# Carrying a trip's last two heads into the next one, and picking row numbers with short fused instructions

## The chip, the core and the metric

The kernel runs on one core of a Trainium2 chip. The metric is the time of one execution on the device, in microseconds (us). The core has five engines that each follow a program of their own, in order, and wait for one another by semaphores: PE (TensorE, matrix multiplication), DVE (VectorE), ACT (ScalarE), POOL (GpSimd) and SP (SyncE, which here only issues DMAs).

## The reference, cut to what matters

The reference is a small vision transformer for 64 images: patches of 16 by 16 pixels give 197 tokens of width 64 for each image (196 patches and a class token); then come attention with 16 heads and rotary positions, a feed-forward layer with 8 routed experts and a shared one, linear attention with a gate, and, last, a memory layer with 8 heads. The two edits below lie in the memory layer. For each token and head it takes the 16 best of 64 scores on either side, the 16 best of the pairs of these, and sums 16 rows of a table of 4096 rows per head with softmax weights:

```python
scores, idx = jax.lax.top_k(sim, PK_TOPK)            # 16 of 64, on both sides
index = (idx0[..., :, None] + idx1[..., None, :]).reshape(b, n, HEADS, PK_TOPK * PK_TOPK)
score = (scores[0][..., :, None] + scores[1][..., None, :]).reshape(b, n, HEADS, PK_TOPK * PK_TOPK)
final_scores, pk_idx = jax.lax.top_k(score, FINAL_TOPK)
final_indices = jnp.take_along_axis(index, pk_idx, axis=-1)
final_scores = jax.nn.softmax(final_scores, axis=-1)
...
k = jnp.einsum('bnhk,bnhkd->bnhd', kv_scores, keys_table[ind])
v = jnp.einsum('bnhk,bnhkd->bnhd', kv_scores, values_table[ind])
```

An attention over the tokens of each image with these k and v ends the model.

## The kernel before

The 64 images go through the first three layers in 32 pairs (`pair`). Their tokens are then cut into 99 tiles of 128 rows for the memory layer, and the last attention (`reader`) goes by images again. All three kinds of work are interleaved by `schedule`, which every engine runs with functions of its own (lines 99 to 160). A trip is three tiles; a tile is 32 ticks. In each tick every engine does one step of the images (`pair`, 96 steps in a trip), one of the preparation of the next tile (`front`), one of the reader (96 steps in a trip, two images), and its share of `dense`. There are 33 trips: 0 and 1 without a reader, in a loop; 2 to 30 with all three kinds of work, in a loop; 31 and 32 without images.

One of the 8 heads is computed by matrix products over its whole part of the table (`dense`, lines 748 to 762, 999 and 1452). The other seven (`NG`) are gathered. Their path in a tile:

- `front` on DVE finds the scores' best places (lines 1341 to 1400). `placef` then says which of `NC` = 50 candidate pairs was chosen, for 7 heads with 16 choices each. To turn a place into a row number, the kernel compares all 50 candidates with it (line 1408, into `onehot`), multiplies by the candidates' row numbers `pairs` (line 1412) and adds up (line 1413). It does this for two heads at a time and the last alone, so in four rounds of three instructions; a round takes two of the tick steps. Line 1416 writes `rows_at` and lets POOL go on.
- `head` on POOL issues 16 gather DMAs for one head (line 1099), into one of three buffers `G`. It first waits until ACT has scaled what was in that buffer, and at a tile's first head also for `rows_at`. Heads are called at ticks 0, 5, 10, 14, 19, 23 and 28 of a tile.
- `scale` on ACT multiplies the 16 gathered pieces of a head by their weights (line 1019). The schedule places it in the three ticks after the call of the next head.
- `total` on DVE adds the 16 pieces up into `kv_sum` (line 1469), when the head after the next is called. For a tile's last head, SP's `total` then writes `kv_sum` out to `kv_rows` (line 468).

At the end of a trip the last two heads are finished at once: `total` of the last but one, all 16 steps of `scale` of the last, and its `total`. Only then does an engine begin the next trip. The reader of a trip reads `kv_rows` of tiles that are done: SP waits for `kv_out` and loads `r_h`, `r_x` and `r_kv` (line 476) in tick 0; PE waits for these loads in its tick 1 (line 792).

The line numbers here and in the rows are those of the kernel before.

Of the kernel before, what the change touches and what calls it, by code (L numbers as in the profile page):

```python
# [8 lines left out]
ALU = mybir.AluOpType  # L9
ACT = mybir.ActivationFunctionType  # L10
AX = mybir.AxisListType
# [11 lines left out]
HV, NK, TOPK = 8, 64, 16  # L23
# [54 lines left out]
FRONT_STEPS = 156  # L78
FRONT_REST = 5
# [15 lines left out]
QUIET = 5  # L95
RING = 2
# [3 lines left out]
def run(gen, steps):  # L100

    for _ in range(steps if gen else 0):
        next(gen)


def share(k, steps, ticks):

    return (k + 1) * steps // ticks - k * steps // ticks if k >= 0 else 0


def schedule(eng, pair, front, dense, head, scale, total, reader):
# [11 lines left out]
    def trip(i, images, ahead, read):  # L123

        last = scaled = scaling = None
        for b in range(TRIP):
            t, nxt = TRIP * i + b, ahead(b)
            keys = dense(t, b, nxt is not None)
            for k in range(TICKS):
# [5 lines left out]
                run(read, 1)  # L135
# [10 lines left out]
        total(*scaled)  # L146
        run(scale(*last), TOPK)
        total(*last)

    def full_trip(i, read):  # L150
        trip(i, pair(i + 1), lambda b: front(TRIP * i + b + 1, (b + 1) % TRIP, i), read)

    PAIRS = B // 2
    with eng.Fori(0, 2) as i:
        full_trip(i, None)
    with eng.Fori(0, PAIRS - 3) as r:
        full_trip(r + 2, reader(r, TRIP * (r + 2)))
    for i in range(PAIRS - 1, NTILES // TRIP):
        trip(i, None, lambda b: front(TRIP * i + b + 1, (b + 1) % TRIP, None) if TRIP * i + b + 1 < NTILES else None, reader(i - 2, TRIP * i))
    run(reader(PAIRS - 1, NTILES), 2 * READS)  # L160


def tower(nc, c, h3_rows, xn4_rows, kv_rows, dense_rows, out):
# [18 lines left out]
    with ExitStack() as ctx:  # L182
# [208 lines left out]
        with nc.Block() as block:  # L391
# [724 lines left out]
            def _(dve):  # L1116
# [214 lines left out]
                def front(t, b, i):  # L1331
# [72 lines left out]
                    for g0 in range(0, NG, HG):  # L1404
                        nh = min(HG, NG - g0)
                        gh = slice(g0, g0 + nh)
                        one = onehot[:, 0:nh]
                        own.step(nc.vector.tensor_tensor(one.rearrange("p h k c -> p (h k) c"), iota[:].unsqueeze(1).to_broadcast([TILE, nh * TOPK, NC]),
                                                         placef[:, gh, :].rearrange("p h k -> p (h k)").unsqueeze(2).to_broadcast([TILE, nh * TOPK, NC]), ALU.is_equal))
                        yield  # L1410
                        own.wait()
                        own.link(nc.vector.tensor_tensor(one, one, pairs[:, 1, ND + g0:ND + g0 + nh, :].unsqueeze(2).to_broadcast([TILE, nh, TOPK, NC]), ALU.mult))
                        own.step(nc.vector.tensor_reduce(rowf[:, gh, :], one, AX.X, ALU.add))
                        yield
                        own.wait()
# [189 lines left out]
```

How the kernel before makes its waits and increments, by code:

```python
def wait_apart(eng, sem, value, met):  # L36
    value = value if isinstance(value, int) else eng.to_reg(value)
    eng.wait_ge(*met)
    eng.wait_ge(sem, value)
# [12 lines left out]
    def wait(self, met=None):  # L55
        if met:
            wait_apart(self.eng, self.sem, self.base + self.n, met)
        else:
            self.eng.wait_ge(self.sem, self.base + self.n)
# [332 lines left out]
            @block.sync  # L392
# [7 lines left out]
                for dst, name in ((wpkT, "wpkT"), (keysT, "keysT"), (offs[:], "offs"), (iota[:], "iota"),  # L400
                                  (r_wq[:], "wq_mem"), (r_wo[:], "wo_mem"), (masks_in[:, 0, :], "causal0"), (masks_in[:, 1, :], "causal1")):
                    sp.dma_start(dst, c[name]).then_inc(consts_in, 16)
                for q in range(ND * CHUNKS // GROUP):
                    sp.dma_start(dense_rows[q].rearrange("p (c d) -> p c d", c=GROUP), c["table"][q * GROUP * TILE:(q + 1) * GROUP * TILE, :].rearrange("(c p) d -> p c d", c=GROUP)).then_inc(copied, 16)
                sp.wait_ge(consts_in, CONSTS)
                sp.wait_ge(setup, SETUP)
                sp.wait_ge(copied, 16 * ND * CHUNKS // GROUP)
# [7 lines left out]
                def pair(i):  # L415
# [6 lines left out]
                            yield  # L422
                        sp.wait_ge(S["xn4"], i * 2 + u + 1)
                        for src, dst in ((h[u], h3_rows), (xn[u], xn4_rows)):
# [58 lines left out]
                schedule(sp, pair, front, dense, head, scale, total, reader)
                sp.wait_ge(r_out, 32 * B)
                for u in range(2):
```

## Time and profile before

| | us |
|---|---|
| median of 3 runs | 16016.99 |
| lowest and highest of the runs | 16003.01 and 16017.46 |
| the profiled execution | 15986.38 |
| its span, from the first instruction to the last | 15984.6 |

| engine | busy us | share of the span |
|---|---|---|
| PE | 11799.9 | 74% |
| POOL | 11293.7 | 71% |
| DVE | 9507.4 | 59% |
| ACT | 8139.4 | 51% |

The granted clock of TensorE was 0.631 of full speed in the mean. No engine is busy all the time. The profile has a page that sums the span up, and the trace behind it can be asked for stretches: groups of instructions by line, who waited for whom, and the instructions in order of time. In a row of the timeline stand the start, the duration, the engine, the line, the operation, what it writes and reads, and, in brackets, how long the engine had been idle before it and what ended that. `issue` means that it waited for nothing that the profile shows.

### The profile page before, as it was taken

Reading aid. Unit: us, or ns where it says so; the run is one execution under the profiler, and the core shown is the slowest. Engines: PE = TensorE matmul, PEld = TensorE weight load, DVE = VectorE, ACT = ScalarE, POOL = GpSimd, SP = SyncE. Lnnn points to the kernel's source line nnn. Section 1 sums busy time; section 2 is a strip of 40 time slices with the busy share of each in tenths; the row PEclk is TensorE's granted clock in tenths of the full one; section 3 lists DMA queues with packets and bytes.
Section 4 is the critical chain, followed back from the end, with each engine's and each line's share of the span. In section 5 each row is a group of like instructions: output and inputs, shape, how many; then the busy total and the mean of one; then the engine's idle time right before and its main releaser. Section 6 shows DMA issues by size and latency. Waiting matters only on the chain. (4 is left out here: it accounts for less than half of the span.)

```text
span 15984.6 us, 238759 instructions
## 1 busy us (share of the span) xinstructions
PE 11799.9 (74%) x63618; PEld 9959.9 (62%) x63618; DVE 9507.4 (59%) x35131; ACT 8139.4 (51%) x24928; POOL 11293.7 (71%) x11093
## 2 busy tenths in 40 slices
PE   6777777778777777777777777777777777777644
PEld 5666666666666666666666666666666666666533
DVE  4666666666565656665656656566666565666542
ACT  2555555555555555555555555555545555555432
POOL 1777777777777777777777777777777777777774
PEclk6666666666666666656666666666666665665555
DMA  1222222222222222222222222222222222222221
GB/s 40 72 69 76 72 70 71 72 74 68 73 72 69 72 73 69 73 72 69 72 73 69 74 72 72 69 72 75 67 73 71 69 73 73 69 73 71 74 74 45
DMA packets 599282, 1121.81 MB, mean 70 GB/s; under 512 B 279137, under 2 KB 284595, under 8 KB 597654
## 3 DMA queue, kind: packets, MB, share of 16 engines
q0 software_dynamic: 354816, 727.37, 18.1%
q1 hardware_dynamic: 242966, 377.42, 7.8%
q8 instruction: 577, 9.45, 0.3%
q14 instruction: 923, 7.56, 0.2%
HBM read 1042.37 MB, written 63.72 MB: 69 GB/s over the span
## 5 line engine op out<-in xcount | busy, mean ns | idle before, releaser
L1099 POOL DMA_INDIRECT G<-in_table,rows_at x11088 | 11293.4, 1019 | 4522.5 <-issue 3305.2
L1019 ACT ACTIVATE GW<-G,weight 128x128 f32<-128x128 f32 x11088 | 3643.3, 490 | 775.8 <-DMA G<-in_table,rows_at 416.0
L1452 DVE SCALAR_TENSOR_TENSOR E<-ps_d,E 128x256 f32<-128x256 f32 x1584 | 667.5, 421 | 2727.5 <-ACT E L999 2718.8
L748 PE MATMUL ps_a<-T,E 128*128 128x128 f32 x6336 | 1630.3, 404 | 339.5 <-DVE E L1452 334.2
L1469 DVE TENSOR_REDUCE kv_sum<-GW 128x128 f32<-128x2048 f32 x693 | 1577.3, 2276 | 455.2 <-ACT GW L1019 455.2
L748 PEld LDWEIGHTS ps_a<-T,E 128*128 128x128 f32 x6336 | 1321.4, 290 | 538.3 <-issue 519.4
L760 PE MATMUL ps_d<-sT,c_pick 128*128 128x128 f32 x6336 | 1480.9, 379 | 16.3 <-ACT sims L982 16.3
L911 ACT ACTIVATE P_hid<-ps,nb,rq 99x99 f32<-99x99 f32 (+1 forms) x2048 | 948.5, 476 | 815.8 <-DVE nb L1210 793.1
L760 PEld LDWEIGHTS ps_d<-sT,c_pick 128*128 128x128 f32 x6336 | 1328.7, 291 | 47.7 <-issue 47.7
L594 PE MATMUL ps<-v,PT 99*99 99x64 f32 x6144 | 823.7, 290 | 362.6 <-DVE O L1219 362.6
L594 PEld LDWEIGHTS ps<-v,PT 99*99 99x99 f32 x6144 | 772.0, 209 | 389.6 <-DVE O L1219 389.2
L516 PE MATMUL ps<-c_ident,xn 99*64 99x99 f32 x384 | 96.4, 354 | 1216.3 <-DVE xn L1158 1216.3
L650 PE MATMUL ps<-xT,c_wqq_w 64*128 64x198 f32 x2304 | 872.1, 533 | 110.2 <-ACT P_hid L944 110.0
L641 PEld LDWEIGHTS ps<-c_w,P_hid 128*99 128x99 f32 x4608 | 727.8, 257 | 350.4 <-issue 180.0
L641 PE MATMUL ps<-c_w,P_hid 128*99 128x64 f32 x4608 | 818.6, 351 | 159.5 <-ACT P_hid L944 159.5
L547 PE MATMUL ps<-xT,c_wqq_w 64*128 64x198 f32 x2048 | 827.3, 555 | 0.0
L516 PEld LDWEIGHTS ps<-c_ident,xn 99*64 99x64 f32 x384 | 34.7, 138 | 1251.1 <-issue 1251.1
L570 PE MATMUL ps<-kT,qr_late 128*99 128x99 f32 (+1 forms) x4096 | 805.3, 341 | 0.0
L1037 ACT ACTIVATE r_kT<-ps_r 64x396 f32<-64x396 f32 x256 | 126.5, 494 | 1299.3 <-PE ps_r L808 1299.3
L539 PEld LDWEIGHTS ps<-ones,qsq_OT 64*99 64x99 f32 x4096 | 699.3, 275 | 113.2 <-issue 101.6
L650 PEld LDWEIGHTS ps<-xT,c_wqq_w 64*128 64x128 f32 x2304 | 630.1, 301 | 200.2 <-ACT P_hid L944 159.7
L539 PE MATMUL ps<-ones,qsq_OT 64*99 64x1 f32 x4096 | 733.5, 299 | 6.1 <-ACT qsq_OT L901 5.9
(220 smaller groups left out, 23866.2 us busy)
## 6 DMA issues: line engine op xcount, KB each, us to landing
T<-dense_rows SPq DMA_DIRECT2D x792, 256.0 KB
G<-in_table,rows_at POOLq DMA_INDIRECT x11088
kv_rows<-kv_sum SPq DMA_DIRECT2D x99, 512.0 KB
r_kv<-kv_rows SPq DMA_DIRECT2D x64, 792.0 KB
pix<-in_pixT SPq DMA_DIRECT2D x66, 594.0 KB, 8.2
xb<-xn_rows SPq DMA_DIRECT2D x99, 32.0 KB
r_h<-h_rows SPq DMA_DIRECT2D x64, 49.5 KB
r_x<-xn_rows SPq DMA_DIRECT2D x64, 49.5 KB
```

Source lines behind the costliest of these rows:

```text
L539: mm = nc.tensor.matmul(ps[0][0:TT, QSS + t * HQ + hh:QSS + t * HQ + hh + 1], qsq[:, hh % (HQ // 2), tok(t)], ones[:], start=True, stop=True)
L547: mm = nc.tensor.matmul(ps[2 + n % 2][:, a * NP:(a + 1) * NP], wqq[:, 2 * n + a, :], xT, start=True, stop=True)
L570: mm = nc.tensor.matmul(bank[0:TT, a * w:(a + 1) * w], qr[:, h0 + a, tok(t)], kT[:, 0:w], start=False, stop=(a == nh - 1))
L594: mm = nc.tensor.matmul(o, PT[n % 2][:, col:col + TT], v[:, s, :], start=(s == 0), stop=(s == t))
L641: mm = nc.tensor.matmul(out, hid[:, e % KEEP, f, tok(t)], k["w2"][:, e, f, :], start=(f == 0), stop=(f == 1))
L650: mm = nc.tensor.matmul(ps[2 + e % 2][:, f * NP:(f + 1) * NP], w1[:, e, f * 128:(f + 1) * 128], xT_moe, start=True, stop=True)
L748: mm = nc.tensor.matmul(ps_a[:, h * 2 * D:(h + 1) * 2 * D], E[(n - 2) % 3][:, a * TILE:(a + 1) * TILE], T[at2 // GROUP % RING][:, at2 % GR ...
L760: mm = nc.tensor.matmul(bank[:, a * TILE:(a + 1) * TILE], pick[:, (at + a) * TILE:(at + a + 1) * TILE], sT[:, h * TILE:(h + 1) * TILE], st ...
L911: e = nc.scalar.activation(P[:, n % KEEP, a * w:(a + 1) * w], ps[2 + n % 2][0:TT, a * w:(a + 1) * w], ACT.Exp, scale=rq[:, t, hh:hh + 1], ...
L1019: ins = nc.scalar.activation(scaled_rows[:, :, j], rows[:, j * 2 * D:(j + 1) * 2 * D], ACT.Copy, scale=weight[b][:, g, j:j + 1])
L1099: pool.indirect_dma_start(G[(b * NG + g) % SLOTS][:, j * 128:(j + 1) * 128], None, c["table"], bass.IndirectOffsetOnAxis(ap=rows_at[b][:, ...
L1469: added = nc.vector.tensor_reduce(kv_sum[:, :, hh, :], scaled_rows.rearrange("p (a d) k -> p a d k", a=2), AX.X, ALU.add)
```

## The change

The last two heads of a trip are no longer finished at its end. `schedule` hands them to the next trip, as it does from tile to tile within a trip: in the next trip's tick 0 comes the `total` of the last but one, in ticks 1 to 3 the `scale` of the last, in tick 5 its `total` and the write to `kv_rows`. After the last trip they are finished as before. Trip 0 has none to take over, so trips 0 and 1 are written out instead of looped. Because `kv_rows` is written later, the reader starts at tick 8 (`LATE`), and its 96 steps are spread over the 88 ticks that are left, so that 8 ticks have two of them.

In `front`, each of the 112 choices of a tile gets one fused instruction over 50 elements that compares, multiplies and accumulates; its result goes to `rowf`. They are cut into 11 pieces, one per tick step, where the twelve long instructions took 8. What follows (`rows_at` and the rest of `front`) comes three ticks later, and `FRONT_REST`, the empty steps at the end, goes from 5 to 2.

```diff
-FRONT_STEPS = 156
-FRONT_REST = 5
+FRONT_STEPS = 256
+FRONT_REST = 2
...
+LATE = 8
+OH_PIECES = 11
...
-    def trip(i, images, ahead, read):
-
-        last = scaled = scaling = None
+    def trip(i, images, ahead, read, carried=True):
+
+        t = TRIP * i - 1
+        scaled, last = ((t, TRIP - 1, HV - 2), (t, TRIP - 1, HV - 1)) if carried else (None, None)
+        scaling = None
...
-                run(read, 1)
+                run(read, share(b * TICKS + k - LATE, 2 * READS, TRIP * TICKS - LATE))
...
-        total(*scaled)
-        run(scale(*last), TOPK)
-        total(*last)
...
-    with eng.Fori(0, 2) as i:
-        full_trip(i, None)
+    full_trip(0, None, False)
+    full_trip(1, None)
...
+    t = NTILES - 1
+    total(t, TRIP - 1, HV - 2)
+    run(scale(t, TRIP - 1, HV - 1), TOPK)
+    total(t, TRIP - 1, HV - 1)
     run(reader(PAIRS - 1, NTILES), 2 * READS)
...
-                    for g0 in range(0, NG, HG):
-                        nh = min(HG, NG - g0)
-                        gh = slice(g0, g0 + nh)
-                        one = onehot[:, 0:nh]
-                        own.step(nc.vector.tensor_tensor(one.rearrange("p h k c -> p (h k) c"), iota[:].unsqueeze(1).to_broadcast([TILE, nh * TOPK, NC]),
-                                                         placef[:, gh, :].rearrange("p h k -> p (h k)").unsqueeze(2).to_broadcast([TILE, nh * TOPK, NC]), ALU.is_equal))
-                        yield
-                        own.wait()
-                        own.link(nc.vector.tensor_tensor(one, one, pairs[:, 1, ND + g0:ND + g0 + nh, :].unsqueeze(2).to_broadcast([TILE, nh, TOPK, NC]), ALU.mult))
-                        own.step(nc.vector.tensor_reduce(rowf[:, gh, :], one, AX.X, ALU.add))
+                    for piece in range(OH_PIECES):
+                        for j in range(piece * NG * TOPK // OH_PIECES, (piece + 1) * NG * TOPK // OH_PIECES):
+                            hh, kk = divmod(j, TOPK)
+                            own.step(nc.vector.scalar_tensor_tensor(out=onehot[:, hh % HG, kk, :], in0=iota[:], scalar=placef[:, hh, kk:kk + 1], in1=pairs[:, 1, ND + hh, :],
+                                                                    op0=ALU.is_equal, op1=ALU.mult, accum_out=rowf[:, hh, kk:kk + 1]))
                         yield
                         own.wait()
```

## Rows read from the trace of the kernel before

**Rows 1.** The page's costliest group: POOL's gathers, busy, mean ns, idle before them.

```profile
L1099 POOL DMA_INDIRECT G<-in_table,rows_at x11088 | 11293.4, 1019 | 4522.5 <-issue 3305.2
```

**Rows 2.** Buffer `G`, trips 2 to 30: what idleness before its instructions waited for.

```profile
  issue: 2898.8, 9431
  ACT GW L1019: 895.7, 272
  DVE kv_sum L1469: 293.5, 167
  DVE rows_at L1416: 4.6, 15
```

**Rows 3.** Timeline of POOL: the fourth and the fifth head of trip 14.

```profile
6944.89 0.95 POOL L1099 DMA_INDIRECT G<-in_table,rows_at  x1 [13.22 <-ACT GW L1019]
...
6970.55 0.94 POOL L1099 DMA_INDIRECT G<-in_table,rows_at  x1 [5.92 <-ACT GW L1019]
```

**Rows 4.** Timeline of SP: the writes that end trips 0, 13 and 14.

```profile
764.85 0.36 SPq L468 DMA_DIRECT2D kv_rows<-kv_sum  x1
...
6896.93 0.36 SPq L468 DMA_DIRECT2D kv_rows<-kv_sum  x1
...
7368.49 0.36 SPq L468 DMA_DIRECT2D kv_rows<-kv_sum  x1
```

**Rows 5.** Timeline of all engines from the end of trip 13 into trip 14.

```profile
6887.70 4.21 PE L523 MATMUL ps<-c_patch_w,pix 128*99 128x64 f32 x24
6889.38 4.88 ACT L1019 ACTIVATE GW<-G,weight 128x128 f32<-128x128 f32 x16 [2.41 <-DVE kv_sum L1469]
6894.30 2.29 DVE L1469 TENSOR_REDUCE kv_sum<-GW 128x128 f32<-128x2048 f32 x1 [5.01 <-ACT GW L1019]
...
6897.39 0.29 DVE L1167 TENSOR_TENSOR h<-ps,c_embed_add 99x128 f32<-99x128 f32 x1 [0.80 <-issue]
...
6903.69 0.39 PE L713 MATMUL ps_d<-c_ident,xb 128*64 128x128 f32 x1 [3.48 <-DMA xb<-xn_rows]
...
6909.87 0.51 PE L792 MATMUL ps_r<-c_ident,r_x 99*64 99x99 f32 x2 [5.79 <-DMA r_kv<-kv_rows]
```

**Rows 6.** Timeline of ACT: first scaling of trip 1 (no reader) and of trip 14.

```profile
787.11 1.66 ACT L1019 ACTIVATE GW<-G,weight 128x128 f32<-128x128 f32 x5
...
6931.86 1.67 ACT L1019 ACTIVATE GW<-G,weight 128x128 f32<-128x128 f32 x5
```

**Rows 7.** Windows: length, busy PE, PEld, DVE, ACT, POOL; granted clock, DMA share, GB/s.

```profile
6872.00:7343.00 471.00, 363.24 (x1971) 307.07 (x1972) 290.08 (x1074) 251.65 (x768) 342.79 (x337) 0.63 0.27 72
...
6985.00:7027.00 42.00, 32.85 (x216) 30.50 (x217) 35.08 (x59) 24.49 (x87) 32.10 (x29) 0.76 0.24 63
```

**Rows 8.** Groups of DVE in trip 14: one of the three long kinds.

```profile
L1412 DVE TENSOR_TENSOR sims<-sims,pairs 128x1600 f32<-128x1600 f32 (+1 forms) x12 | 19.3, 1608 | 0.0
```

**Rows 9.** Timeline of DVE: the start of one tick with long instructions.

```profile
6995.78 0.42 DVE L1452 SCALAR_TENSOR_TENSOR E<-ps_d,E 128x256 f32<-128x256 f32 x1 [2.84 <-ACT E L999]
...
6997.63 1.81 DVE L1412 TENSOR_TENSOR sims<-sims,pairs 128x1600 f32<-128x1600 f32 x1
6999.48 1.82 DVE L1413 TENSOR_REDUCE rowf<-sims 128x32 f32<-128x1600 f32 x1
```

**Rows 10.** Timeline of DVE: short instructions, with two per-partition scalars and in pairs.

```profile
7108.81 0.48 DVE L1157 TENSOR_SCALAR g<-xn,mv,rstd 99x64 f32<-99x64 f32 x1
7109.03 0.30 DVE L1158 TENSOR_SCALAR g<-xn,mv,rstd 99x64 f32<-99x64 f32 x1
...
7121.14 0.07 DVE L1384 MATCH_VALUE_LOAD place<-best,pairs 128x8 f32 x1
7121.19 0.20 DVE L1384 FIND_INDEX8 place<-best,pairs 128x8 uint32<-128x50 f32 x1
7121.31 0.07 DVE L1384 MATCH_VALUE_LOAD place<-best,pairs 128x8 f32 x1
```

**Rows 11.** Timeline of POOL: a gather issued beside DVE's line 1412.

```profile
6998.38 1.88 POOL L1099 DMA_INDIRECT G<-in_table,rows_at  x1 [0.30 <-issue]
```

More of the change, by code:

```diff
@@ L145, in trip, with full_trip @@
                     run(scaling, share(off - 1, TOPK, 3))
-        total(*scaled)
-        run(scale(*last), TOPK)
-        total(*last)
-    def full_trip(i, read):
-        trip(i, pair(i + 1), lambda b: front(TRIP * i + b + 1, (b + 1) % TRIP, i), read)
+    def full_trip(i, read, carried=True):
+        trip(i, pair(i + 1), lambda b: front(TRIP * i + b + 1, (b + 1) % TRIP, i), read, carried)
     PAIRS = B // 2
-    with eng.Fori(0, 2) as i:
-        full_trip(i, None)
+    full_trip(0, None, False)
+    full_trip(1, None)
     with eng.Fori(0, PAIRS - 3) as r:
```

## Prediction, made before the changed kernel was run

> **What bounds the kernel now.** The page comes first, and it points at POOL: its 11,088 gathers take 1.019 us each and leave 0.30 us between them [rows 1]. That is 1.32 us a gather, 442 us for the 336 of a trip and 14,600 us in all, nine tenths of the span. The second view is that of the waits on buffer `G`, which is where POOL and ACT meet. In trips 2 to 30 POOL waited 895.7 us for ACT's scaling, while the list has no DMA in it: ACT never waited for a gather to land [rows 2]. So in these 29 trips POOL is not the bound. It runs ahead, fills its three buffers and waits, most of all for the first scaling of a trip [rows 3]. What sets the pace is the chain of ticks through PE, DVE and ACT. Third, the timeline of SP gives a trip's length, 7368.49 - 6896.93 = 471.6 us [rows 4]. POOL's 442 us lie below it: a trip can lose some 29 us before POOL stops it. The windows show what the ticks are made of: in trip 14 PE was busy 363 of 471 us and DVE 290, but in a stretch of the row numbers (1408 to 1413) DVE was busy 35.1 of 42 us [rows 7]. There DVE is nearly the bound, elsewhere it has room.
>
> **The edge between trips, taken away.** I read it in the timeline [rows 5]. PE has the pixels' product ready at 6887.70 + 4.21 = 6891.9, but DVE takes it at 6897.39, since it first waits for 16 scalings (4.88 us) and adds them up (2.29 us). Without these it could start at 6891.9: -5.5 us. SP stood behind the same sum, so `xb` came late and PE waited 3.5 us: -3.5. PE then waited 5.8 us for `r_kv`, whose load needs the write of 6896.93. With the change that write is issued at tick 5 and PE's wait stands in tick 9. Four ticks of 471.6 / 96 = 4.9 us are 20 us, and write plus load took 6909.87 - 6896.93 = 12.9 us [rows 5], so it is hidden: -5.8. Sum -14.8 us.
>
> **What takes its place.** The two totals (2 x 2.3 us) stand now in ticks 0 and 5, ahead of DVE's next step. Within a trip the same totals stand in every fourth or fifth tick. I count two thirds: +3. The 4.9 us of scaling lie in ticks 1 to 3, where ACT waits for PE anyway: 0 (cover gone, 4.9). On SP the write to `kv_rows` moves past the first two loads of `T`, `xb` and the pixels, which then come earlier, and ahead of the reader's loads, which wait for it in any case. By the code SP's next load of `T` comes some ticks after the reader's loads, so nothing urgent is queued behind that wait.
>
> **The reader.** It loses ticks 0 to 7. Its cost at the start is visible: from the write to the first scaling it is 787.11 - 764.85 = 22.3 us without a reader and 6931.86 - 6896.93 = 34.9 with one [rows 4, 6], so 12.6 us, of which 5.8 are the wait above. The other 6.8 are work that moves to later ticks at the same price. New are eight ticks with two steps. By the code, six of these pairs hold an empty step. Two make PE wait out a round through DVE and ACT, about 1.5 us each: +3 (bounds 0 and 8 x 2 = 16). The edge and the reader together: -14.8 + 3 + 3 = -8.8 us a trip, bounds -15 and +4.
>
> **The fused instructions.** Removed are twelve long ones a tile. Line 1412 has 19.3 us a trip [rows 8], lines 1408 and 1413 have the same, so 57.9 us a trip, 19.3 a tile. Added are 112 over 50 elements, and the trace has none like them: two tensors, a per-partition scalar and a sum. Its nearest rows [rows 10]: the search over 50 elements starts 0.12 us before the next instruction (7121.19 to 7121.31), and the small load ahead of it takes 0.05 (7121.14 to 7121.19). An instruction with two per-partition scalars over 64 elements stands 0.22 us before the next, 0.09 more than 50 to 64 elements would need alone, so one scalar costs about 0.05. If reading out the sum is a second short instruction, as the load is, a choice costs 0.12 + 0.05 + 0.07 = 0.24 us. Lower bound 0.12 (nothing for scalar and sum), upper bound 0.35 (0.20 for the search's whole duration without overlap, plus 0.05 and 0.10). At 0.24 a tile needs 112 x 0.24 = 26.9 us, 7.6 more than now; the bounds are 13.4 and 39.
>
> The Trainium skill ("VectorE: DVE Perf Modes", on two Vector instructions with no wait between them) says that an operation which also writes out its accumulator is two instructions, the main one and an accumulator read; no run here shows it yet. Were it one only, the sum would lose the 0.07 and a tile would need 19 us. The same page (on the errata) says that short instructions pay a fixed cost each and asks for 512 elements or more, which speaks against this change; the trace agrees in kind, with 0.12 us for 50 elements where a rate of 1600 in 1.81 us [rows 9] would give 0.06.
>
> How much of the 7.6 us is on the path? Now the work comes in lumps: ticks with 1.8 us, in which DVE then idles 2.84 us for ACT, and ticks with 3.6 us and no idle time [rows 9]. After, eleven ticks have 2.45 us each. A heavy tick gets 1.2 us shorter (three a tile: -3.6), a light one longer within its idle time (+1), the short last pair +0.6, and three more ticks get 2.45 us each, of which I count 55%: +4.0. That is +2.0 a tile, +6 a trip; bounds -16 (at 0.12, all of it gained) and +40 (at 0.35, two thirds of 3 x 19.7).
>
> **POOL.** A long two-tensor instruction of DVE holds POOL up: the gather beside line 1412 took 1.88 us instead of 0.94 [rows 9, 11]. The mean is 1.019, so all holds together cost (1.019 - 0.94) x 112 = 8.8 us a tile, of which I give 3.5 to these lines. With short ones a hold is short. In 29 trips this is worth nothing, since POOL waits there. Trips 0, 1, 31 and 32 are nearer to POOL's pace; with 3.5 us a tile less, nine of their twelve tiles give -30 us. `rows_at` comes three ticks (15 us) later; POOL has its buffers for a tile's first head at tick 26 and the rows at 27 instead of 24, and the data is needed at tick 38, so it costs nothing. The two trips written out instead of looped: 0.
>
> **Sum.** A trip: -8.8 + 6 = -2.8 us; 29 trips: -81; the ends: -30. On the profiled execution 15,986 - 111 = 15,875 us. It lay 31 us under the median of the runs (16,017), so against these: 15,906 us. Its own range, with 3 us a trip either way, is 15,800 to 16,000.
>
> **Rivals.**
>
> 1. Cheap instructions. The sum's read-out costs nothing visible and a choice takes 0.18 us, 20.2 us a tile. Heavy ticks shrink by 1.8 us and the three added ticks cost half of theirs: -2 a tile, -6 a trip. With -8.8: -14.8 x 29 - 30 = -459, so 15,558 us. For it: the loads at 0.05 us overlap well. Against it: a per-partition scalar costs something already, and so does a load.
>
> 2. DVE becomes the bound of eleven ticks (the other side). A choice takes 0.30 us or more: 33.6 us a tile, 14.3 more, of which half is exposed because DVE was busy 35 of 42 us in this stretch before [rows 7]: +7 a tile, +21 a trip. With -8.8: +12.2 x 29 - 30 = +324, so 16,341 us. It decides from about 0.26 us a choice, where the edge's 8.8 us are used up. For it: DVE's busy share. The mechanism in this kernel would be that a fused instruction reads two f32 tensors and sums as well, so that its 50 elements are paid twice, 50 x 1.81 / 1600 = 0.06 us more [rows 9], which is 0.24 + 0.06 = 0.30 us. The Trainium skill has this as a rule ("Vector Engine (DVE) Microarchitecture Reference", points that are easy to get wrong): this shape with two sources in SBUF that aren't bf16 runs at half throughput. The trace has two f32 tensors at full rate on line 1412, but without a sum, so it neither confirms nor refutes it.
>
> 3. The edge was all. Every tick-side cost is hidden and the trips fall to POOL's pace: (471.6 - 442) x 29 + 30 = 888 less, so 15,129 us. For it: POOL's waits of 13.2 and 5.9 us at the trip's start [rows 3] add up to 19 us. Against it: those waits are an effect of the tick chain, not a cause.
>
> 4. The reader's wait only moves: `r_kv` isn't there at tick 9, and PE waits as before. -2.8 + 5.8 = +3 x 29 - 30 = +57, so 16,074 us.
>
> **How the numbers follow.** Forecast 0.40; rival 1 0.20; rival 2 0.22; rival 3 0.08; rival 4 0.10. The predicted time is 15,906 us. A measurement can tell about 0.2% (32 us) from no change. Faster by more: of the forecast 0.30, rivals 1 and 3 0.28, so 0.58. Within: of the forecast 0.08, of rival 4 0.03, so 0.11. Slower: of the forecast 0.02, rival 2 0.22, of rival 4 0.07, so 0.31. For 8 in 10 the range reaches from just under rival 1 to rival 2, 15,530 to 16,340 us; rival 3 and the outer halves of 1 and 2 are left out.
>
> **What would show it.** In the timeline of DVE: the distance from one fused instruction to the next (0.24), and a second instruction for the sum. At the edge: no row of 16 scalings in one piece, DVE's line for `h` right behind the pixels' product, no wait of PE for `r_kv`. DVE's group for the row numbers at 27 us a tile. POOL's wait for ACT at a trip's fourth head near 5 us instead of 13. If ACT comes to wait for gathers in trips 2 to 30, POOL has become the bound and rival 3 is nearer; if DVE has no idle time before its line for `E` in these ticks, rival 2 is.

## The result, and the profile after

The changed kernel takes 15023.35 us, median of 4 runs (14994.58 to 15045.72), against 16017.22 for the kernel before on the same chip (4 runs, 16003.01 to 16021.56): a ratio of 0.938, 95% interval 0.9363 to 0.9397. That is 994 us less where 111 were forecast, and it lies below the range. The lines after `front` have moved: 1019 is now 1024, 1099 is 1104, 792 is 797; 1412 now means the fused instruction, 1452 and 1469 are the same.

The page of the changed kernel, its engines and some of its groups (columns as in [rows 1]):

```profile
span 14992.6 us, 258243 instructions
PE 11727.3 (78%) x63618; PEld 9951.4 (66%) x63618; DVE 9777.2 (65%) x56119; ACT 8048.7 (54%) x24870; POOL 10610.1 (71%) x11093
...
L1104 POOL DMA_INDIRECT G<-in_table,rows_at x11088 | 10609.8, 957 | 4214.4 <-issue 3308.0
...
L1412 DVE SCALAR_TENSOR_TENSOR sims<-iota,placef,pairs 128x50 f32<-128x50 f32 x11088 | 2223.3, 266 | 2.0
L1452 DVE SCALAR_TENSOR_TENSOR E<-ps_d,E 128x256 f32<-128x256 f32 x1584 | 666.2, 421 | 2190.5 <-ACT E L1004 2176.7
...
L1412 DVE DVE_READ_ACCUMULATOR sims<-iota,placef,pairs 128x1 f32 x11088 | 889.6, 80 | 0.0
```

DVE does more (9777 us against 9507) and 21,000 more instructions, and the kernel is faster. PE was busy for 11,727 us against 11,800, in 992 us less span: what has gone is nearly all time in which PE stood. POOL's gather went from 1019 ns [rows 1] to 957.

Timeline of DVE in the changed kernel, one tick with fused instructions, up to its line for `E`:

```profile
6449.43 0.26 DVE L1412 SCALAR_TENSOR_TENSOR sims<-iota,placef,pairs 128x50 f32<-128x50 f32 x1
6449.62 0.07 DVE L1412 DVE_READ_ACCUMULATOR sims<-iota,placef,pairs 128x1 f32 x1
6449.62 0.26 DVE L1412 SCALAR_TENSOR_TENSOR sims<-iota,placef,pairs 128x50 f32<-128x50 f32 x1
...
6451.55 0.08 DVE L1412 DVE_READ_ACCUMULATOR sims<-iota,placef,pairs 128x1 f32 x1
6451.55 0.41 DVE L1452 SCALAR_TENSOR_TENSOR E<-ps_d,E 128x256 f32<-128x256 f32 x1
```

Eleven choices lie between 6449.43 and 6451.55: 0.193 us each. The second instruction, which reads the sum out, starts at the very time of the next choice. It costs nothing visible. A tile needs 112 x 0.193 = 21.6 us, 2.3 more than the 19.3 of before [rows 8], not 7.6.

Timeline of all engines in the changed kernel, from the last ticks of a trip into the next:

```profile
6460.77 3.14 ACT L1024 ACTIVATE GW<-G,weight 128x128 f32<-128x128 f32 x10 [2.09 <-DVE kv_sum L1469]
...
6469.07 1.96 ACT L1024 ACTIVATE GW<-G,weight 128x128 f32<-128x128 f32 x6
...
6470.10 2.93 PE L528 MATMUL ps<-c_patch_w,pix 128*99 128x64 f32 x24
...
6473.16 0.29 DVE L1172 TENSOR_TENSOR h<-ps,c_embed_add 99x128 f32<-99x128 f32 x1 [3.42 <-PE ps L528]
...
6474.12 2.29 DVE L1469 TENSOR_REDUCE kv_sum<-GW 128x128 f32<-128x2048 f32 x1
...
6479.31 0.40 PE L718 MATMUL ps_d<-c_ident,xb 128*64 128x128 f32 x1 [1.74 <-DMA xb<-xn_rows]
```

The pixels' product is ready at 6473.03 and DVE takes it at 6473.16; before, 5.5 us lay between the two [rows 5]. The total now stands in the new trip's tick 0.

The length of a trip, from the timeline of SP, over 24 trips: the 12th and the 84th write to `kv_rows`, of the kernel before,

```profile
2154.23 0.36 SPq L468 DMA_DIRECT2D kv_rows<-kv_sum  x1
...
13533.08 0.36 SPq L468 DMA_DIRECT2D kv_rows<-kv_sum  x1
```

and of the changed one:

```profile
2070.07 0.36 SPq L473 DMA_DIRECT2D kv_rows<-kv_sum  x1
...
12688.67 0.36 SPq L473 DMA_DIRECT2D kv_rows<-kv_sum  x1
```

(13533.08 - 2154.23) / 24 = 474.1 us, and 442.4 after: -31.7 us a trip, 919 us in 29 trips. The other 75 us lie in the four trips outside that loop and at the ends.

A trip can be split further. A window of 10,000 us gives PE's busy share; times the trip's length, that is PE's busy and idle time in a trip. Of the kernel before (columns as in [rows 7]),

```profile
3000.00:13000.00 10000.00, 7644.60 (x41578) 6456.98 (x41576) 6130.53 (x22635) 5309.59 (x16181) 7225.63 (x7084) 0.64 0.27 71
```

and of the changed one:

```profile
3000.00:13000.00 10000.00, 8160.90 (x44524) 6933.97 (x44522) 6744.20 (x38587) 5601.09 (x17293) 7263.78 (x7592) 0.64 0.28 77
```

Before: 0.7645 x 474.1 = 362.4 us busy and 111.7 idle. After: 361.1 busy and 81.4 idle. The number of products in a trip is the same within 0.7% in all kernels here (1962 to 1975). Busy time goes with the granted clock: times the mean clock of its execution it is 226 to 231 us in every kernel of the table. Idle time is what PE waits. This split is used for all the runs. It is that of the profiled executions, which lie up to 50 us from the median of a kernel's runs, so up to 1.7 us a trip.

### The profile page after: what moved, and what is told of

It is laid out like the page before. It is cut to its first block, busy times and chain, and to the rows that moved or that the text cites. A ratio compares the mean times of both kernels' runs of the same rounds, so it can differ in the third digit from the quotient of the medians.

```text
span 14992.6 us, 258243 instructions
## 1 busy us (share of the span) xinstructions
PE 11727.3 (78%) x63618; PEld 9951.4 (66%) x63618; DVE 9777.2 (65%) x56119; ACT 8048.7 (54%) x24870; POOL 10610.1 (71%) x11093
## 4 chain that ended last, share of the span: by engine, by line
PE 37%; DVE 26%; ACT 17%; issue 11%; POOL 8%; DMA 0%; SPq 0%; ACTq 0%; DVEq 0%; POOLq 0%
ACT GW L1024 8%; POOL G L1104 8%; DVE kv_sum L1469 4%; DVE sims L1412 3%; PE ps L552 3%; PE ps_a L753 3%; PE ps L544 3%; PE ps L655 3%; DVE ranks L1350 2%; PE ps_d L765 2%; PE ps L646 2%; ACT P_hid L916 2%; PE ps_d L724 2%; PE ps L599 2%; PE ps L626 2%
## 5 line engine op out<-in xcount | busy, mean ns | idle before, releaser
L1104 POOL DMA_INDIRECT G<-in_table,rows_at x11088 | 10609.8, 957 | 4214.4 <-issue 3308.0
L1412 DVE SCALAR_TENSOR_TENSOR sims<-iota,placef,pairs 128x50 f32<-128x50 f32 x11088 | 2223.3, 266 | 2.0
L765 PE MATMUL ps_d<-sT,c_pick 128*128 128x128 f32 x6336 | 1486.1, 381 | 15.5 <-ACT sims L987 15.5
L655 PE MATMUL ps<-xT,c_wqq_w 64*128 64x198 f32 x2304 | 847.1, 515 | 138.0 <-ACT P_hid L949 138.0
L1412 DVE DVE_READ_ACCUMULATOR sims<-iota,placef,pairs 128x1 f32 x11088 | 889.6, 80 | 0.0
L646 PEld LDWEIGHTS ps<-c_w,P_hid 128*99 128x99 f32 x4608 | 696.4, 249 | 193.6 <-issue 154.3
L552 PE MATMUL ps<-xT,c_wqq_w 64*128 64x198 f32 x2048 | 819.7, 555 | 0.0
L646 PE MATMUL ps<-c_w,P_hid 128*99 128x64 f32 x4608 | 779.4, 341 | 19.5 <-ACT P_hid L949 19.5
L891 ACT ACTIVATE logs<-mv,eps_ln 99x2 f32<-99x2 f32 x320 | 94.5, 295 | 1239.1 <-DVE mv L1157 1236.5
```

Source lines behind the costliest of these rows:

```text
L552: mm = nc.tensor.matmul(ps[2 + n % 2][:, a * NP:(a + 1) * NP], wqq[:, 2 * n + a, :], xT, start=True, stop=True)
L646: mm = nc.tensor.matmul(out, hid[:, e % KEEP, f, tok(t)], k["w2"][:, e, f, :], start=(f == 0), stop=(f == 1))
L655: mm = nc.tensor.matmul(ps[2 + e % 2][:, f * NP:(f + 1) * NP], w1[:, e, f * 128:(f + 1) * 128], xT_moe, start=True, stop=True)
L765: mm = nc.tensor.matmul(bank[:, a * TILE:(a + 1) * TILE], pick[:, (at + a) * TILE:(at + a + 1) * TILE], sT[:, h * TILE:(h + 1) * TILE], st ...
L1104: pool.indirect_dma_start(G[(b * NG + g) % SLOTS][:, j * 128:(j + 1) * 128], None, c["table"], bass.IndirectOffsetOnAxis(ap=rows_at[b][:, ...
L1412: own.step(nc.vector.scalar_tensor_tensor(out=onehot[:, hh % HG, kk, :], in0=iota[:], scalar=placef[:, hh, kk:kk + 1], in1=pairs[:, 1, ND ...
```

## The experiments

All ratios are against the kernel before on the same chip, with the 95% interval.

| kernel | median us | ratio | trip | PE busy | PE idle |
|---|---|---|---|---|---|
| before | 16017 | 1 | 474.1 | 362.4 | 111.7 |
| late_reader_only | 15404.41 | 0.9629 [0.9613, 0.9645] | 454.0 | 364.8 | 89.2 |
| carry_only | 15233.82 | 0.9528 [0.9512, 0.9544] | 447.8 | 365.7 | 82.1 |
| fused_only | 15897.09 | 0.9946 [0.9928, 0.9964] | 471.8 | 356.4 | 115.3 |
| late_fused | 15225.7 | 0.9509 [0.9487, 0.9531] | 452.3 | 363.3 | 88.9 |
| changed | 15023.35 | 0.938 [0.9363, 0.9397] | 442.4 | 361.1 | 81.4 |
| late3_only | 15998.39 | 0.9977 [0.9967, 0.9987] | 474.2 | 369.7 | 104.5 |
| late16_only | 16043.9 | 0.9999 [0.999, 1.0009] | 476.9 | 377.5 | 99.3 |
| after_late6 | 15411.8 | 0.9631 [0.9606, 0.9656] | 456.4 | 369.2 | 87.2 |
| after_late7 | 15191.05 | 0.9492 [0.9475, 0.9509] | 450.7 | 366.2 | 84.4 |
| after_late9 | 15006.4 | 0.9372 [0.9354, 0.9391] | 444.0 | 360.6 | 83.4 |
| after_late10 | 15454.18 | 0.9675 [0.9645, 0.9705] | 458.0 | 364.3 | 93.7 |
| after_late16 | 15630.21 | 0.9747 [0.9731, 0.9763] | 464.7 | 371.0 | 93.7 |
| after_free7 | 15721.07 | 0.9831 [0.9815, 0.9847] | 467.2 | 367.3 | 99.9 |
| pieces8 | 15188.97 | 0.9492 [0.9475, 0.951] | 449.9 | 369.3 | 80.6 |
| pieces12 | 15051.81 | 0.9418 [0.9394, 0.9442] | 443.7 | 360.4 | 83.3 |
| level_long | 15193.29 | 0.9474 [0.9459, 0.949] | 447.9 | 365.9 | 82.1 |
| first_image_late | 15837.72 | 0.9914 [0.9892, 0.9936] | 469.1 | 364.8 | 104.3 |
| second_image_late | 16172.81 | 1.0116 [1.0094, 1.0139] | 480.1 | 370.8 | 109.3 |

**The parts one by one.** carry_only is the changed kernel with the twelve long instructions put back; fused_only is the kernel before with nothing but the fused ones.

```diff
 carry_only, against the changed kernel
-FRONT_STEPS = 256
-FRONT_REST = 2
+FRONT_STEPS = 156
+FRONT_REST = 5
-                    for piece in range(OH_PIECES):
...
+                    for g0 in range(0, NG, HG):
...
 fused_only, against the kernel before: the same, the other way round
```

> The new schedule (two heads carried over, reader from tick 8) with the twelve long instructions of the kernel before. Theory A, the edge gave most of it: the edge and the reader's wait are worth about 25 us a trip, not 8.8, so about 15,250 us. Theory B, the fused instructions gave most of it: only the 8.8 us a trip of the prediction, so about 15,740 us.

> The schedule before, with only the row numbers picked by 112 fused instructions in 11 pieces. Theory A: near 15,900 us, since DVE has 2.9 us a tile more to do and only evens out its ticks. Theory B: about 16 to 20 us a trip less, so about 15,400 us. If the two edits only work together, both single ones stay above 15,600 us.

late_reader_only is the kernel before with one line of the schedule changed; its trips still end with their own two heads.

```diff
+LATE = 8
-                run(read, 1)
+                run(read, share(b * TICKS + k - LATE, 2 * READS, TRIP * TICKS - LATE))
```

> The kernel before with one change: the reader starts at tick 8 and has its 96 steps in 88 ticks; heads are finished at the trip's end as before. If PE's wait for the reader's load is what the edge costs and the doubled steps are nearly free, 6 to 10 us a trip less: 15,720 to 15,850 us. If the doubled steps cost what I gave them as an upper bound (16 us a trip), no gain or a loss: 16,000 to 16,300 us.

Measured: the late start alone gives 585 us, carrying the heads on top of it 170, and the fused instructions on top of both 211; alone they give 92. The three add up to 966 of the 994 us; the other 28 are the difference between the two times of the kernel before, 15,990 us beside these variants and 16,017 beside the changed kernel. The window of late_reader_only:

```profile
3000.00:13000.00 10000.00, 8035.01 (x43393) 6804.97 (x43391) 6391.93 (x23623) 5475.43 (x16847) 7622.44 (x7403) 0.64 0.28 75
```

PE's idle time goes from 111.7 to 89.2 us a trip, at nearly the same busy time. So a line that I had taken for the smallest part of the change holds most of it.

What PE waited for in 3000 to 13000, the largest and the one of the reader's load: (engine and what it writes, the one waited for, us in total, times, longest) in the kernel before,

```profile
PE ps L516 <- DVE xn L1158: 765.5, 127, 11.3
PE ps L567 <- ACT P_hid L911: 276.7, 214, 3.4
PE ps L594 <- DVE O L1219: 248.4, 101, 6.0
PE ps_r L792 <- DMA r_kv<-kv_rows: 180.4, 42, 7.2
```

and in late_reader_only:

```profile
PE ps L517 <- DVE xn L1159: 780.5, 132, 11.3
PE ps L568 <- ACT P_hid L912: 191.9, 157, 3.0
PE ps L595 <- DVE O L1220: 143.9, 58, 3.1
```

The wait for `r_kv` is gone (8.6 us a trip, over the 21.1 trips of this window). But the waits of the images' attention in the layers (lines 567 and 594) fell as well, from 24.9 us a trip to 15.2. Nothing was done to these lines, which belong to the images and not to the reader. The 8.6 us are two waits a trip, one for each image of the reader: 42 in 21.1 trips.

**Is it the wait at the start?** The same line with other first ticks, on the kernel before: `LATE = 3` (late3_only) and `LATE = 16` (late16_only).

> As late_reader_only, but the reader starts at tick 3 instead of 8. Write and load of the rows took 12.9 us, less than three ticks. If the wait for the load is all that the late start removed (8.5 us a trip over both images), this run keeps only that: near 15,750 us, no more, and the rest of the 20 us a trip comes from the order of the steps. If the 20 us a trip all come from the wait and what hangs on it, it keeps the whole gain: near 15,400 us.

> As late_reader_only, but from tick 16: 96 steps in 80 ticks, 16 ticks with two steps. If the place of the reader's steps against the images' steps matters (heavy ones apart): the time changes by several us a trip either way, outside 15,350 to 15,460 us. If only the wait mattered and doubled steps are free: 15,404 us as with tick 8. If doubled steps cost: 3 us a trip more, 15,500 us.

Neither is worth much: -38 us and nothing. Yet both take away the same things at the start as tick 8 does. The write that ends trip 13 and the first scaling after it, in late_reader_only,

```profile
6659.37 0.36 SPq L469 DMA_DIRECT2D kv_rows<-kv_sum  x1
...
6680.85 1.66 ACT L1020 ACTIVATE GW<-G,weight 128x128 f32<-128x128 f32 x5
```

in late3_only,

```profile
6895.84 0.36 SPq L469 DMA_DIRECT2D kv_rows<-kv_sum  x1
...
6918.67 1.67 ACT L1020 ACTIVATE GW<-G,weight 128x128 f32<-128x128 f32 x5
```

and in late16_only:

```profile
6940.68 0.36 SPq L469 DMA_DIRECT2D kv_rows<-kv_sum  x1
...
6962.32 1.67 ACT L1020 ACTIVATE GW<-G,weight 128x128 f32<-128x128 f32 x5
```

These are 21.5, 22.8 and 21.6 us, against 34.9 before [rows 4, 6]. All three save 12 to 13 us here, and only the start at tick 8 keeps them. Where do the others lose them? The totals on DVE stand in fixed ticks, so they date the ticks. The first one of a trip is in tick 10; after the write that ends trip 13 it is, in the kernel before,

```profile
6948.96 2.27 DVE L1469 TENSOR_REDUCE kv_sum<-GW 128x128 f32<-128x2048 f32 x1
```

and in late_reader_only:

```profile
6695.68 2.27 DVE L1470 TENSOR_REDUCE kv_sum<-GW 128x128 f32<-128x2048 f32 x1
```

That is 52.0 us after the write [rows 4] in the one and 36.3 in the other. The same for 24 trips (4 to 27), mean in us, with PE's busy and idle time in brackets; the stretches go from the write that ends a trip to the total in tick 10, from there to the total in tick 46, and from there to the next such write:

| kernel | to tick 10 | 10 to 46 | 46 to the end |
|---|---|---|---|
| before | 51.9 (38.9, 13.0) | 180.6 (141.3, 39.2) | 241.7 (182.4, 59.2) |
| late_reader_only | 36.2 (30.0, 6.2) | 178.4 (144.7, 33.7) | 239.4 (189.9, 49.4) |
| late3_only | 45.9 (36.9, 9.1) | 180.5 (139.5, 41.0) | 247.7 (193.1, 54.6) |
| late16_only | 36.0 (29.7, 6.3) | 187.1 (146.7, 40.4) | 253.7 (201.1, 52.6) |
| first_image_late | 36.1 (30.0, 6.1) | 190.3 (148.5, 41.8) | 242.7 (186.4, 56.3) |
| second_image_late | 51.5 (38.9, 12.6) | 180.9 (142.2, 38.8) | 247.6 (190.2, 57.4) |

Up to tick 46 second_image_late has the schedule of the kernel before, and its totals lie within 0.5 us of that kernel's: so exact is the comparison. The start is worth the same wherever the reader begins at tick 8 or later, 15.7 to 15.9 us. What differs is what is paid afterwards: nothing in late_reader_only, which gains another 4.4 us, and more than all of it in late16_only. late3_only has a gain of 6.0 us at tick 10 and gives it back; part of that is a plain wait, PE's for DVE's `r_xT` (110.8 us in 42 waits of its window, 6.7 before). In late_reader_only PE is busy for 8.9 us less before tick 10 and for 10.9 us more after it, so the work does come back. But PE idles 15.3 us less in these later ticks: the moved work fills time in which PE stood.

The split of a whole trip says the same of the other two. The windows of late3_only,

```profile
3000.00:13000.00 10000.00, 7796.17 (x41529) 6620.09 (x41529) 6127.09 (x22611) 5296.58 (x16173) 7227.50 (x7079) 0.62 0.27 71
```

and of late16_only:

```profile
3000.00:13000.00 10000.00, 7917.11 (x41309) 6751.07 (x41310) 6095.15 (x22499) 5233.61 (x16054) 7191.08 (x7050) 0.61 0.26 71
```

PE's idle time does fall in both, by 7.2 and 12.4 us a trip. But its busy time rises by 7.3 and 15.1 in a whole trip, for the same products: the granted clock is 0.62 and 0.61 instead of 0.64. That is no accident of one execution. late16_only had a mean clock of 0.607 to 0.612 in ten runs and late3_only 0.617 to 0.623 in ten, the kernel before 0.626 to 0.632 in 19 runs on the same chip.

**Which half of the reader?** Only the first of a trip's two images late (ticks 8 to 47), or only the second (56 to 95):

```diff
 first_image_late
-                run(read, 1)
+                run(read, share(b * TICKS + k - LATE, READS, READS - LATE) if b * TICKS + k < READS else 1)
 second_image_late
-                run(read, 1)
+                run(read, 1 if b * TICKS + k < READS else share(b * TICKS + k - READS - LATE, READS, READS - LATE))
```

> The schedule before, with the reader's first image of a trip in ticks 8 to 47 (48 steps in 40 ticks) and its second in ticks 48 to 95 as before. If the 20 us a trip of late_reader_only come from the start of the trip: it keeps nearly all, 15,400 to 15,500 us. If they come from the second image's place: it keeps only the wait, 15,750 to 15,900 us.

> The schedule before, with the reader's first image as before and its second in ticks 56 to 95. It is the complement of first_image_late: if each half has its own share, the two gains add up to about 600 us. If the start of the trip is all: 16,000 us, or slower for the denser steps.

Against 15,991 us for the kernel before on their chip, the one gives 154 us and the other costs 181. These two aren't the halves of late_reader_only, which spreads the 96 steps as a whole: its second image starts at tick 52, not 56, and its first has 44 ticks, not 40. So they don't show whether halves add up. The table above shows what they do. first_image_late has the whole gain of the start (15.8 us at tick 10), gives 10.8 back by the end of its first image and is level from there on; of its second image it keeps the wait for `r_kv` (62.0 us in 21 waits, 2.95 a trip). second_image_late gains 8.2 us by tick 55, where that second wait lay, and then gives 14.2 back.

**Doubled steps.** With `LATE = n` in the changed kernel, n steps of the reader share their tick with another one, so its shift against the images is n ticks at the start of the trip and falls to nothing by its end. after_late10 and after_late16 have more such steps, after_late7 and after_late6 fewer. after_free7 starts at tick 7 and puts its extra steps only where they don't depend on one another (in one tick four steps, in another three). Its shift is therefore 7 ticks through most of the first image and 3 through most of the second.

```diff
 after_late6, 7, 9, 10, 16, against the changed kernel
-LATE = 8
+LATE = 6
 after_free7
-LATE = 8
+LATE = 7
+EXTRA = {40: 1, 44: 3, 84: 1, 88: 2}
-                run(read, share(b * TICKS + k - LATE, 2 * READS, TRIP * TICKS - LATE))
+                j = b * TICKS + k - LATE
+                run(read, 1 + EXTRA.get(j, 0) if j >= 0 else 0)
```

> The changed kernel with the reader from tick 16 instead of 8. Same question beside the carried heads and the fused instructions: 15,023 us if the place of the steps is indifferent, over 15,100 us if the denser reader costs, under 14,950 us if later is better.

> The changed kernel with the reader from tick 10: between tick 8 (15,023 us) and tick 16 (15,630 us). If the cost grows evenly with the number of doubled steps: 15,023 + 600 x 2 / 8 = 15,170 us. If it depends on which steps meet: off that line by more than 80 us either way.

> The changed kernel with the reader from tick 7: seven doubled ticks, three of them with pairs of steps that wait for each other through ACT or DVE (12 and 13, 26 and 27, 19 and 20 of an image), where tick 8 has other pairs. If the time is set by the start tick and the thinning alone: within 40 us of 15,023. If it is set by which steps meet: 15,080 to 15,400 us.

> The changed kernel with the reader from tick 7 and its seven extra steps put where they don't depend on one another (steps 40 and 41, and 45 to 47 of each image, with step 0 of the second image). If doubled steps that wait for each other are what a dense reader costs: at or below 15,023 us, and well below after_late7. If it is rather where the reader's steps lie against the images' steps: it can come out slower than after_late7, 15,100 to 15,500 us, though it has not one dependent pair.

> The changed kernel with the reader from tick 9. If the phase between the reader's steps and the images' steps decides, nothing smooth is to be expected between 8 (15,023) and 10 (15,454): a coin's toss between a gain and up to +400 us, my guess +200. If only the start and the doubled steps counted, it would be within 30 us of the changed kernel.

> The changed kernel with the reader from tick 6. Tick 7 gave +168 us. If the distance from tick 8 counts smoothly, +350 us; if each tick of phase makes another set of pairs, the time is not in line with 7 and 8. The waits alone (the load of r_kv, hidden from tick 5 on by the timeline) would make it 0.

By the first tick, 6, 7, 8, 9, 10, 16, the changed kernel takes 15,412, 15,191, 15,023, 15,006, 15,454 and 15,630 us. (The kernel before took 15,991 to 16,036 us on the chips of these runs.) Ticks 8 and 9 are equal within their intervals, and one tick on either side of the two costs 168 and 448 us. I had guessed +200 us for tick 9. after_free7, without a doubled step that waits for the first, is the slowest of all: 698 us over the changed kernel and above every time that I had expected of it. So it isn't the waiting pairs that cost. The totals date this loss too: against after_late7, which starts at the same tick, it loses 15.6 of its 16.6 us a trip between ticks 78 and 92, and 10.8 of them by tick 87, while it has one step of the reader in each tick. after_late10 loses 15.1 of its 15.5 us a trip against the changed kernel between ticks 10 and 32. So the losses are local. What all these kernels differ in is which reader step shares a tick with which step of the images; that this is the cause is argued from the shifts, no run changed one pair alone. In some places the loss is a plain wait: in after_late10 PE waited

```profile
PE ps_r L834 <- ACT r_P L1052: 309.4, 141, 8.0
```

where the changed kernel has

```profile
PE ps_r L834 <- ACT r_P L1052: 89.1, 73, 2.5
```

That is 14.2 us a trip against 3.9, and PE's idle time is 12.3 us a trip longer in all. In after_late7 and after_late6 more of the loss is clock: busy +5.1 and +8.1, idle +3.0 and +5.8.

**The carried heads and POOL.** In carry_only POOL's waits, in 3000 to 13000, are

```profile
POOL G L1104 <- issue: 2286.5, 7504, 0.3
POOL G L1104 <- ACT GW L1024: 0.6, 2, 0.3
```

and ACT's wait for gathers, which no trip of the loop had before [rows 2], is

```profile
ACT GW L1024 <- DMA G<-in_table,rows_at: 120.5, 65, 5.4
```

This is rival 3's sign. A gather takes 1.026 us there and 0.305 lie between two, 447 us for 336, and the trip is 447.8: this kernel is at POOL's pace. So POOL might hide what carrying is worth to the ticks. late_fused (fused instructions and `LATE = 8`, heads not carried) takes POOL out of the comparison, since with 956 ns a gather POOL needs 424 us.

```diff
 late_fused, against fused_only
+LATE = 8
-                run(read, 1)
+                run(read, share(b * TICKS + k - LATE, 2 * READS, TRIP * TICKS - LATE))
```

> The kernel before with the reader from tick 8 and the 112 fused instructions in 11 pieces, but each trip still ends with its own last two heads. It takes POOL's pace out of the comparison: with the long instructions a gather takes 1.026 us and 0.30 us lie between two, 446 us a trip, and the new schedule with the long instructions ran at 447.7 us a trip, so what carrying is worth to the ticks could not be read there. If carrying takes the edge away as predicted (-5.5 - 3.5 + 3 = -6 us a trip; the r_kv wait is gone with the late reader), this kernel is 6 us a trip slower than the changed one: 442.4 + 6 = 448 us, about 15,200 us. If carrying is worth more once POOL does not cap it, it is at 452 us or more (15,310). If fused instructions gave all of the 211 us, it is at 15,404 - 211 = 15,190; if they only lifted POOL's cap and are worth 2.4 us a trip to the ticks as in the old schedule, 454.0 - 2.4 = 451.6 us and 15,310 us.

Measured 15225.7 us, 202 over the changed kernel. PE's idle time is 88.9 us a trip there and 81.4 when the heads are carried: -7.5. With the long instructions it was 89.2 and 82.1: -7.1. Carrying is worth 7 us a trip either way; POOL had reached the ticks' pace without holding them up.

level_long has carry_only's long instructions cut to one head each, so seven even ticks a tile instead of eight in lumps.

```diff
 level_long, against carry_only
-FRONT_STEPS = 156
-FRONT_REST = 5
+FRONT_STEPS = 165
+FRONT_REST = 6
-                    for g0 in range(0, NG, HG):
...
+                    for g0 in range(NG):
```

> carry_only with the long instructions evened out: one head a round, three instructions of 800 elements in one tick step, seven ticks of 2.9 us instead of eight of 1.8 and 3.6; nothing fused, DVE's work 0.6 us a tile more. If the fused version's gain over carry_only (7 us a trip) comes from even ticks: 15,080 to 15,180 us. If it comes from small pieces (2.0 us a tick) or from not holding up POOL: no gain, 15,200 to 15,350 us.

It takes 41 us less than carry_only, between the two ranges that I had expected. (By the ratios it is 86 us, since the kernel before took 16,036 us on its chip and 15,990 on that of carry_only. So up to 1.6 us of the trip may be the chip's.) The trip is no shorter (447.9 us, PE idle 82.1 again), although POOL waits for ACT again:

```profile
POOL G L1104 <- ACT GW L1024: 395.7, 225, 7.4
```

Within that bound even ticks are worth nothing in the loop, and the 41 us lie outside it. POOL is nearest to its pace in the trips outside the loop, as the prediction had it, and its gather was 43 ns shorter (983 ns): four trips of 336 gathers would give 58 us by my estimate.

**How many pieces.** The fused instructions in 8 or in 12 ticks of a tile instead of 11.

```diff
 pieces8
-FRONT_REST = 2
-OH_PIECES = 11
+FRONT_REST = 5
+OH_PIECES = 8
 pieces12
-FRONT_REST = 2
-OH_PIECES = 11
+FRONT_REST = 1
+OH_PIECES = 12
```

> The changed kernel with the 112 fused instructions in 8 pieces instead of 11, five empty steps at the end of front as before: the row numbers come three ticks earlier, the pieces are 14 instructions (2.7 us) instead of 10 (2.0 us). If short pieces matter: slower by 3 to 8 us a trip, 15,110 to 15,250 us. If POOL's waits for the row numbers matter (some 6 us a trip in the changed kernel): faster, about 14,900 us.

> The changed kernel with 12 pieces of the fused instructions (9 or 10 instructions, 1.8 us) and one empty step. If shorter pieces are better in themselves: 14,990 to 15,020 us. If 11 only happens to fit (steps that meet others in the same tick): anywhere from 15,050 to 15,250 us, as with 8 pieces.

Twelve pieces are level with eleven. Eight lose 166 us, with no more idle time of PE (80.6 against 81.4) but 8.2 us more busy time a trip. The granted clock was 0.623 to 0.626 in its four runs; the changed kernel's was 0.631 to 0.636. None of the kernels here beats the changed one by more than its interval; after_late9 equals it.

## Why the prediction was wrong, by its own steps

**What bounds the kernel: right.** POOL still waits for ACT in the loop (385.3 us in trips 2 to 30, 895.7 before [rows 2]), ACT not for a gather, and the trip (442.4) is longer than POOL's 424.

**The edge: right.** Of -14.8 us, 9 belong to the carried heads, and +3 was set against them for the totals in ticks 0 and 5. That makes -6, and the idle time fell by 7.1 and 7.5. DVE takes the pixels' product 0.13 us after it is ready, as forecast; the wait for `xb` fell only from 3.5 to 1.7 us in the edge shown.

**The reader: this is the step that failed.** I wrote that its cost at the start is 12.6 us, of which 5.8 are the wait for `r_kv` and "the other 6.8 are work that moves to later ticks at the same price", and added 3 for doubled steps: -2.8 us a trip for the late start. Measured: -20.1. The start was read nearly rightly (13.4 us less to the first scaling, mean of 24 trips, 15.7 by tick 10), and there are no waits for `r_kv` once both images start late. I had counted only the first of them; the second, 2.95 us a trip, goes too. The error was "at the same price". By the forecast 6.8 + 3 = 9.8 us had to be paid after the start. In first_image_late 10.8 were. In late_reader_only nothing was, and 4.4 more were gained, of which 2.95 are that second wait: PE's busy time came back, but in ticks where PE had idled, and 15.3 us of that idle time are gone. What a moved step costs is set by the ticks in which it lands. Starts at ticks 3 and 16 give the whole gain of the start back, 6 and 19 us. There was a hint in the rows before: lines 567 and 594 wait for ACT and DVE, 25 us of it in a trip, and I read only the waits at the edge. The bounds (-15 and +4 with the edge) were made from what is visible there, with no room for idle time that later ticks could take in.

**The fused instructions: sized wrong, sign wrong.** The term was 0.24 us a choice, with 0.07 for a read-out of its own. The read-out is a second instruction, as the Trainium skill ("VectorE: DVE Perf Modes", on two Vector instructions with no wait between them) says, but it is hidden under the next choice: 0.193 us. That is rival 1's condition (0.18) nearly, and far from rival 2's 0.26. The rule of the Trainium skill ("Vector Engine (DVE) Microarchitecture Reference", points that are easy to get wrong), half throughput for two sources in SBUF that aren't bf16, would by my working give 0.24 + 0.06 = 0.30. No such distance between starts is seen, but the runs don't refute the rule itself: a fused instruction lasts 0.266 us where one with two tensors of 48 elements and no sum (line 1378) lasts 0.200, and its 0.06 would fit in there as well as the scalar's 0.05. At 0.193, the three added ticks cost about what the heavy ones give back: PE's idle time changed by +3.6 us a trip in the old schedule and by -0.3 and -0.7 in the new ones, against +6. The gain (92, 178 and 211 us) came from two places. PE's busy time fell by 6.0, 1.5 and 4.6 us a trip, for which I had no term; the mean clock of the executions was 0.639 against 0.631, 0.630 against 0.630 and 0.635 against 0.631. And 61 to 83 us of each lie outside the loop (the profiled executions are 130, 132 and 238 us shorter, 29 trips of them 69, 49 and 154). The bound of -16 us a trip for a choice of 0.12 us is 18 by its own numbers, 3 x (19.3 - 13.4).

**POOL: right in kind, too small.** I gave 3.5 us a tile for shorter holds. A gather went from 1.019 to 0.957 us, 6.9 us a tile, so nearly all of the 8.8 that holds cost. That is worth nothing inside the loop, as said, and more at the ends: all ends gave 75 us where I had 30. They belong to the fused instructions: outside the 29 trips lie 2235 to 2245 us in the kernels with the twelve long ones (before, late_reader_only, carry_only), 2201 in level_long and 2158 to 2174 in three with fused ones (fused_only, late_fused, changed). My estimate from the gathers, 4 trips x 336 x 0.062 us, is 83. `rows_at` does come late at times (the second row below, trips 2 to 30), which I had at no cost; pieces8, where it comes in time (3.3 us of waits in 10,000), is slower.

```profile
POOL G L1104 <- ACT GW L1024: 385.3, 206, 7.6
POOL G L1104 <- DVE rows_at L1416: 196.4, 65, 4.8
```

**The rivals.** Rival 3's time (15,129) is the nearest, but not its mechanism: POOL's pace was 442 us by its reckoning and is 424 after the change. Its sign, ACT waiting for gathers, came in carry_only alone, and level_long shows that POOL's pace cost little or nothing there. Rival 1 had the right pitch and would give 15,558. Rival 4 is refuted: no wait for `r_kv` is left. The rival that was missing is that the moved work costs nothing where it lands, and in other places more than it did.

The sum with the measured terms: reader -20.1, heads -6.2, fused -5.3, together -31.7 us a trip before rounding and 919 in 29, and some 75 outside: 994. It is the split of the same 994 us, not a second measurement.

**What stays open.** It is shown that the first tick of the reader moves the time by up to 4%, that its start gives 15.7 us a trip from tick 8 on and the rest is decided by what later ticks take back, that neither the waits for `r_kv` nor doubled steps explain that rest, and that it shows partly as idle time and partly as clock. In which ticks two of the kernels lose is shown, but not which pairs of steps are the costly ones. Nor is shown why one order of the same work is granted 0.61 and another 0.64: PE's idle time is no measure of it, as pieces8 idles least and has a low clock.

## What to carry to other kernels

Where several streams of work are interleaved by hand in fixed ticks, the offset between them is a parameter like a tile size. Moving its start by a tick can be worth more than removing a step of it, so price a shift as unknown in both directions, leave a wide range, and measure a sweep. Work that moves is not paid at its old price: it may fall into time in which the engine stood, or make new waits. To find where, date the ticks by an instruction that stands in fixed ticks, and compare kernel with kernel. When you measure, split the trip into TensorE's busy and idle time, since a schedule may win on the one and give it back on the other. Price short instructions by the distance between their starts; a duration or a second instruction in the list isn't a cost yet. And before you cut an engine's work, ask whom its long instructions hold up.

## What the runs showed of the hardware

- A fused choice (two f32 tensors of 128 x 50, a per-partition scalar and a sum) and its accumulator read start 0.193 us after the one before, though they last 0.26 and 0.07 us.
- The long DVE instructions with two tensors hold a gather's issue on POOL up: beside one of them it took 1.88 us instead of 0.94 [rows 3, 11], in the mean 1.014 to 1.028 us with the twelve long ones, 0.983 with those cut to one head, 0.956 to 0.965 with the fused ones.
- The mean granted clock went with the order of the same work, from 0.607 to 0.641 between kernels, repeatably within 0.014 for any one. Within late16_only, the run with 0.607 took 16,056 us and the one with 0.612 took 16,019.
